# A retention and FFN layer on one core: the residual of the last four tiles added by TensorE, their sums kept in four banks

**Trace summary.** The page is one execution under the profiler, slowest core; times in us unless marked ns, Lnnn a source line. Parts: engine busy times, 40 slices in busy tenths (PEclk is TensorE's granted clock), DMA queues, the critical chain, the costliest instruction groups (busy, mean ns, idle before and its releaser), DMA issues.

```text
span 578.4 us, 14053 instructions
## 1 busy us (share of the span) xinstructions
PE 560.5 (97%) x4432; PEld 485.5 (84%) x4432; DVE 514.3 (89%) x1283; ACT 337.2 (58%) x818; POOL 228.6 (40%) x260
## 2 busy tenths in 40 slices
PE   7999999999999999999999999999999999999984
PEld 4788888888888888888888788889999999999984
DVE  7667878999999999999999899999999999888896
ACT  4455766776686676768667744434445545445342
POOL 3211121435334353533434224555654655644420
PEclk9999999999999999999999999999999999999988
DMA  6700110110111011011101000000010100000002
GB/s 209 227 34 29 56 47 12 56 54 22 33 54 45 9 54 54 7 47 54 38 17 36 20 19 1 1 0 2 1 38 1 38 20 19 19 19 19 19 19 92
DMA packets 24983, 22.32 MB, mean 39 GB/s; under 512 B 2025, under 2 KB 21874, under 8 KB 24946
## 3 DMA queue, kind: packets, MB, share of 16 engines
q1 hardware_dynamic: 24130, 20.27, 11.5%
q10 hardware_dynamic: 816, 1.57, 0.8%
HBM read 17.63 MB, written 4.20 MB: 38 GB/s over the span
## 4 chain that ended last, share of the span: by engine, by line
PE 84%; DVE 7%; issue 4%; POOL 3%; ACT 1%; DMA 1%; ACTq 0%; DVEq 0%; POOLq 0%
PE wide_banks L1364 57%; PE wide_banks L1435 9%; PE wide_banks L1412 4%; PE wide_banks L1552 3%; PE wide_banks L1423 3%; PE turn L1461 3%; PE turn L1398 2%; PE wide_banks L1448 2%; DVE shared L854 1%; POOL shared L1325 1%; PE turn L1561 1%; DVE shared L859 1%; DVE shared L676 1%; POOL shared L1330 1%; DMA x<-in_w_in 1%
## 5 line engine op out<-in xcount | busy, mean ns | idle before, releaser
L1330 POOL TENSOR_TENSOR shared<-shared,h_scale 128x704 f32<-128x704 bf16 x31 | 43.0, 1389 | 78.4 <-DVE shared L859 76.1
L1364 PE MATMUL wide_banks<-win_hi,x_hi 128*128 128x512 f32 x192 | 65.4, 422 | 3.6 <-DVE win_lo L937 1.8
L1435 PEld LDWEIGHTS wide_banks<-shared 128*128 128x128 f32 x512 | 62.0, 192 | 2.8
L461 ACT ACTIVATE shared<-opened,rstd 128x64 f32<-128x64 f32 x240 | 63.5, 339 | 1.0
L558 ACT ACTIVATE shared<-wide_banks 128x512 f32<-128x512 f32 x64 | 29.6, 462 | 53.7 <-PE wide_banks L1364 53.2
L1435 PE MATMUL wide_banks<-shared 128*128 128x64 f32 x512 | 60.6, 271 | 0.0
L1364 PE MATMUL wide_banks<-win_hi,x_lo 128*128 128x512 f32 x192 | 60.4, 396 | 0.0
L1364 PE MATMUL wide_banks<-win_lo,x_hi 128*128 128x512 f32 x192 | 60.3, 395 | 0.0
L1364 PE MATMUL wide_banks<-wgu_hi,xq_hi 128*128 128x512 f32 (+1 forms) x192 | 59.7, 392 | 0.6 <-DVE xq_lo L1067 0.6
L427 ACT ACTIVATE shared<-shared 128x704 bf16<-128x704 f32 x32 | 25.3, 791 | 54.6 <-POOL shared L1325 52.2
L1364 PE MATMUL wide_banks<-wgu_lo,xq_hi 128*128 128x512 f32 (+1 forms) x192 | 56.5, 375 | 0.0
(11 more groups left out here) (146 smaller groups left out, 1443.8 us busy)
## 6 DMA issues: line engine op xcount, KB each, us to landing
xf<-in_x_feat SPq DMA_DIRECT2D x32, 128.0 KB, 2.3
tab<-in_tables SPq DMA_DIRECT2D x16, 256.0 KB, 2.7
xt<-in_x_tok SPq DMA_DIRECT2D x32, 128.0 KB, 2.1
out<-x SPq DMA_DIRECT2D x32, 128.0 KB, 1.7
x<-in_w_in ACTq DMA_DIRECT2D x3, 512.0 KB, 5.4
w<-in_w_gu SPq DMA_DIRECT2D x1, 1408.0 KB, 8.8
w<-in_w_down SPq DMA_DIRECT2D x1, 704.0 KB, 10.2
wgu_lo<-pow_dram SPq DMA_DIRECT2D x1, 576.0 KB, 4.4
```

Of the source, the lines that this page charges most:

```text
L461: last = act.activation(gated[:, b, cols], opened[:, b, cols], ACT.Copy, scale=rstd[:, b, 1 + k:2 + k])
L1330: pool.tensor_tensor(over_blocks(hq[:, b]), over_blocks(h_steps[:, b]), spread(h_fp4["scale"][:, b]), ALU.mult).then_inc(h_fp4["ready"], 1)
L1364: last = pe.matmul(dst, lhs, rhs, start=k == 0, stop=k == len(parts) - 1)
L1435: last = pe.matmul(mixed[:, r, DV * at:DV * (at + 1)], ret[:, slot(k)], vs[:, b, DV * k:DV * (k + 1)], start=False, stop=k >= HEADS - 2, s ...
```

**Timings so far.**

- median of three executions: 580.38 us (580.29 to 581.14)
- the profiled execution: 580.19 us, span 578.4 us
- busy: TensorE, VectorE, ScalarE, GpSimd: 560.5, 514.3, 337.2, 228.6 us
- mean granted clock of TensorE: 0.994
- chain that ended last: TensorE 84%, VectorE 7%, issue 4%, GpSimd 3%

**Reference program.**

```python
# x: (2, 2048, 256) f32; 4096 tokens in all
x = _layernorm(x + retention(x))          # 8 heads, gated, with its own projections
xq = fp4_quant_dequant(x)                 # blocks of 16 along the features
h = silu(xq @ wq_gate.T) * (xq @ wq_up.T) # wq: weights through the same fp4 rounding, 256 -> 704
z = fp4_quant_dequant(h) @ wq_down.T      # 704 -> 256
out = _layernorm(x + z)                   # mean and variance over the 256 features
```

**Change tried.** For tiles 28 to 31 the residual is no longer added by VectorE. TensorE multiplies `x1` of the tile by the identity as the first product of the sum (`hold_x1`), and `down` adds its 18 products to that. The sums of tiles 28 to 31 lie in four different banks, of which two are banks of the gate and up products, and stay there: the statistics and the last normalisations (on ScalarE for 28 and 29, on VectorE for 30 and 31) read them from there. The identity product of tile 28 comes ahead of `down` of tile 28, the three others ahead of `turn_h` of tile 30. On VectorE the first four steps of the root chain of tiles 24 to 27 move from between `split_h` of tile 29 and the rounding of the h of tile 31 to behind `split_h` of tile 30; the next four come behind `split_h` of tile 31, and the statistics of tiles 28 and 29 move with them.

```diff
--- before.py
+++ after.py
@@ -305,6 +305,14 @@
         def z_of(b):
 
             return wide_banks[:, 5 + b, 0:DM]
+
+        def summed_on_pe(n):
+
+            return n >= TILES - QUAD
+
+        def z_at(n):
+
+            return proj[:, n - (TILES - 2), 0:DM] if n >= TILES - 2 else z_of(n % 2)
 
         def carried(n):
 
@@ -564,7 +572,7 @@
 
             def norm_out(n, slot, ready):
                 act.wait_ge(quad_ready, QUAD + ready)
-                act.activation(x1[:, n], x1[:, n], ACT.Identity, bias=quad["shift"][:, slot:slot + 1], scale=quad["rstd"][:, slot:slot + 1]).then_inc(out_ready, 1)
+                act.activation(x1[:, n], z_at(n) if summed_on_pe(n) else x1[:, n], ACT.Identity, bias=quad["shift"][:, slot:slot + 1], scale=quad["rstd"][:, slot:slot + 1]).then_inc(out_ready, 1)
 
             def norm_last_x1(n):
                 act.wait_ge(quad_ready, QUAD)
@@ -978,8 +986,11 @@
                 dve.tensor_tensor(x1[:, n], z_of(b), x1[:, n], ALU.add).then_inc(resid2_done, 1)
 
             def out_stats(n, slot):
-                dve.wait_ge(resid2_done, n + 1)
-                dve.bn_stats(stats2[:, slot], x1[:, n]).then_inc(stats2_done, 1)
+                if summed_on_pe(n):
+                    dve.wait_ge(z_done, n + 1)
+                else:
+                    dve.wait_ge(resid2_done, n + 1)
+                dve.bn_stats(stats2[:, slot], z_at(n) if summed_on_pe(n) else x1[:, n]).then_inc(stats2_done, 1)
 
             def quad_moments(last, slots):
                 if last < 0:
@@ -1130,11 +1141,6 @@
                         quad_fine_product(done, slots)
                     elif k == 3:
                         quad_shift(done, slots)
-                if n == TILES:
-                    quad_moments(n - 5, slots)
-                    quad_var(done, slots)
-                    quad_guess(done, slots)
-                    quad_square(done, slots)
                 if quant:
                     h_shift(n - 1, 1 - b)
                 if chain:
@@ -1179,21 +1185,22 @@
                 done = QUAD_STEPS * (TILES // QUAD - 1)
                 if n == TILES + 1:
                     split_h(TILES - 2, 0)
-                    add_out(TILES - 4, 0)
+                    quad_moments(TILES - 5, slots)
+                    quad_var(done, slots)
+                    quad_guess(done, slots)
+                    quad_square(done, slots)
                     out_stats(TILES - 4, 0)
+                elif n == TILES + 2:
+                    split_h(TILES - 1, 1)
                     quad_product(done, slots)
                     quad_fine(done, slots)
                     quad_fine_square(done, slots)
                     quad_fine_product(done, slots)
-                elif n == TILES + 2:
-                    add_out(TILES - 3, 1)
-                    split_h(TILES - 1, 1)
                     out_stats(TILES - 3, 1)
                     quad_poly(done, slots)
                     quad_root(done, slots, TILES - 2 * QUAD)
                     quad_shift(done, slots)
                 else:
-                    add_out(n - 5, 1 - b)
                     out_stats(n - 5, (n - 5) % QUAD)
                 if n == TILES + QUAD:
                     whole_chain(TILES - 1, done + QUAD_STEPS, slots, TILES - QUAD)
@@ -1202,7 +1209,7 @@
 
             def norm_last(n, slot):
                 dve.wait_ge(quad_ready, QUAD + TILES)
-                dve.tensor_scalar(x1[:, n], x1[:, n], quad["rstd"][:, slot:slot + 1], quad["shift"][:, slot:slot + 1],
+                dve.tensor_scalar(x1[:, n], z_at(n), quad["rstd"][:, slot:slot + 1], quad["shift"][:, slot:slot + 1],
                                   ALU.mult, ALU.add).then_inc(last_ready, 1)
 
             def h_to_unit(n, b):
@@ -1561,13 +1568,24 @@
                     last = pe.transpose(turn[:, P * c:P * (c + 1)], xq[:, b, P * c:P * (c + 1)], ident[:])
                 last.then_inc(xT_done, 1)
 
+            def hold_x1(n):
+                if n >= TILES - 2:
+                    pe.wait_ge(h_done, TILES)
+                else:
+                    pe.wait_ge(resid2_done, n - 1)
+                pe.matmul(z_at(n), ident[:], x1[:, n], start=True, stop=False, skip_group_check=True)
+
             def down(n, b):
                 pe.wait_ge(hT_lo_ready, n + 1)
-                need(pe, resid2_done, n - 1)
+                if not summed_on_pe(n):
+                    need(pe, resid2_done, n - 1)
                 if isinstance(n, int) and n == 1:
                     pe.wait_ge(resid_done, TILES)
-                accumulate(z_of(b), [(t[:, b, P * c:P * (c + 1)], w[:, c]) for t, w in
-                                     ((hT_hi, wdown_hi), (hT_hi, wdown_lo), (hT_lo, wdown_hi)) for c in range(FC)]).then_inc(z_done, 1)
+                parts = [(t[:, b, P * c:P * (c + 1)], w[:, c]) for t, w in
+                         ((hT_hi, wdown_hi), (hT_hi, wdown_lo), (hT_lo, wdown_hi)) for c in range(FC)]
+                for k, (lhs, rhs) in enumerate(parts):
+                    last = pe.matmul(z_at(n), lhs, rhs, start=k == 0 and not summed_on_pe(n), stop=k == len(parts) - 1, skip_group_check=True)
+                last.then_inc(z_done, 1)
 
             def ffn_body(n, k):
                 b = k % 2
@@ -1579,6 +1597,9 @@
                     project_out(TILES - LAG + n - 1)
                 if valid(n + 1) and n > 0:
                     turn_xq(n + 1, 1 - b)
+                if n == TILES + 1:
+                    for t in range(TILES - 3, TILES):
+                        hold_x1(t)
                 if valid(n - 3):
                     turn_h(n - 3, 1 - b)
                 if valid(n):
@@ -1590,6 +1611,8 @@
                     project_out(TILES - LAG)
                 if n in (1, 2):
                     turn_gated(TILES - LAG + n, (TILES - LAG + n) % 2)
+                if n == TILES:
+                    hold_x1(TILES - 4)
                 if valid(n - 4):
                     down(n - 4, b)
 
```

**Outcome.** Change in run time: -0.15%.

The kernel takes 579.59 us (median of 22 executions, 579.45 to 580.20) against 580.43 us (22 executions, 580.26 to 581.14): 0.84 us less, ratio 0.9985, 95% interval 0.9979 to 0.9990.

A forecast was written before the change was run, and what follows sets the result against it. With TensorE's pause filled and its clock up, VectorE was taken to limit the start of tile 31's transposes. Terms 0.8 + 0.45 + 0.1 = 1.35 us gave 579.05 us, range 578.4 to 580.2.

The forecast's parts named there:

- the first term: VectorE's queue loses about 0.8 us of root steps ahead of tile 30's split; transposes of tile 31 start 0.8 us earlier.
- The clock: Identity products fill TensorE's 2.09 us pause before tile 30's transposes, clock stays up, TensorE ready for tile 31 at 563.7.
- The price of an identity product: One identity product of 256 columns on TensorE: at most 0.75 us, probably 0.55; four of them 2.2 to 3.0 us.
- The second term: Behind the last projection, VectorE's addition before the statistics goes: 0.45 us.
- The third term: Reading sums from the banks changes the last normalisations by 0.1 to 0.2 us, thought to be to ScalarE's advantage.
- The moved root steps: On VectorE, the root steps moved behind the split of tile 30 fit into its later pauses; no size given.
- The way to slower: Clock falls, identity products take a microsecond each, tile 30's transposes start 1.9 us later, 0.45 back: 581.9 us; slower had 0.06.
- The fallen clock with nothing delayed: TensorE's clock falls despite the identity products but nothing is delayed: 579.9 us; no chance of its own given.
- the last seven microseconds of matrix work: The stretch where the change acts, TensorE and VectorE handing work to each other; TensorE runs without pause from 560.63 to 570.38.

**Why the prediction was right in direction and too large by 0.5 us.**

The prediction was 579.05 us, from 578.4 to 580.2, with a sum of 0.8 us for VectorE's shorter queue, 0.45 us for the last addition and 0.1 us for reading the banks, 1.35 us in all; measured were 579.59 us and 0.84 us. The time lies in the range, which was wide: its upper end is only 0.2 us below the kernel before. A gain of 1.16 us or more had the largest chance, 0.6, and did not come; no change had 0.34.

Times below are counted from the moment at which TensorE starts the transposes of tile 29, ahead of everything that the change touches. For each tile VectorE shifts h, rounds it and, once TensorE has transposed it, splits it; the split releases TensorE's next transposes.

**Main cause of the measured gain.** Two parts of nearly equal size add up. Behind the last projection VectorE no longer adds the residual before it takes the statistics, 0.45 us. And the transposes of tile 31 start 0.44 us earlier (9.16 us instead of 9.60), because four root steps no longer stand on VectorE ahead of the split of tile 30 that releases them. Up to the last stores the traces say 0.94 us, the timed executions 0.84. With the root steps put back and all else as in the changed kernel, the transposes started at 9.60 us as in the kernel before, the last root chain still started 0.45 us earlier, and the kernel took 580.26 us against 580.65: only the addition was left. With the root steps moved and nothing else, the transposes started at 9.16 us, but the last projection did not start earlier (12.47 against 12.44 us), because VectorE had the split of tile 31 behind two additions and eight root steps; that kernel took 580.78 us against 580.65. Putting that split ahead of the second addition did not help either (580.82 against 580.64 us): the last projection writes the bank that this addition reads, and waited for it. So in these runs the moved steps pay their 0.44 us only together with sums that TensorE completes in banks of their own; whether the separate banks would do without TensorE's part was not run.

**The step that failed: the size of the first term.** It was said that the root steps leave about 0.8 us of VectorE's queue ahead of the split of tile 30, and that the transposes of tile 31 start 0.8 us earlier. The shift of h did come 0.82 us earlier. The split came only 0.45 us earlier, because VectorE paused for 0.47 us, where 0.10 is usual, between the shift and the rounding of tile 31. The pause belongs to a place in VectorE's instruction stream: it stands in front of the 384th instruction, three times 128, behind another such pause near 435 us. In the kernel before, that place fell among small operations right behind the split of tile 29, and no pause shows there; taking the root steps out of the stream put the rounding there, with a wait for the end of the shift right ahead of it. With two waits more in the stream, on a semaphore that was full long before, the pause was gone, the transposes of tile 31 started at 8.80 us, and the kernel took 579.44 us against 580.65, 1.21 us less: the predicted first term, 0.8 us, and nearly the whole predicted sum.

That the place is one where VectorE's next instructions are brought in is a reading of mine that fits and is not proved. The page of the profile has, on a queue of the kind "instruction", packets of 8 KB (0.13 MB in 16):

```profile
q8 instruction: 21, 0.34, 0.3%
q14 instruction: 16, 0.13, 0.1%
```

One such packet of q14 starts 0.68 us behind the start of the rounding of tile 31 in the changed kernel and one 0.67 us behind that of the paused operation near 435 us. Where no pause shows, the packet falls into VectorE's split of tile 29, so that the engine is busy meanwhile: it starts at 560.14 us in the kernel before and at 560.62 us in the kernel with two waits more. The Trainium skill, "Runtime: NRT & Kernel Launch", section "Instruction fetch mechanics", says that each engine streams its instructions in through a DMA queue of its own, in blocks of 16 KiB, which it puts at 256 instructions, and that crossing into a new block is mostly hidden. By that size a block of 8 KB would hold 128 instructions, an estimate from the page's figures, and the pause does stand a multiple of 128 behind the one before. The packets of q8 have the page's size here (0.34 MB in 21), those of q14 half of it; no run shows which engines each queue serves. And the crossing was hidden in the kernel before, while in the changed one it cost 0.36 us of the critical path (transposes of tile 31 at 9.16 us instead of 8.80).

**The clock: read rightly, but its fall had cost nothing.** The prediction saw TensorE return at a granted clock of 0.50, the lower level, from a pause of 2.09 us, and expected the identity products to fill the pause, keep the clock up and make TensorE ready for tile 31 at about 563.7 us in the times of the kernel before. They did fill it (0.34 us idle were left), the clock was 1.00, and TensorE was ready at what is 563.6 us there. But in the profiled executions this brought nothing. The kernel before, profiled again, paused for 2.08 us, kept the clock at 1.00 and started the transposes of tile 31 at 9.59 us, against 9.60 at the lower level: at half clock TensorE was done with tile 29 at about the moment at which VectorE's split of tile 30 ended, and at full clock it waited 1.55 us for it. The changed kernel without the three products in the pause (tiles 29 to 31 without their residual) had TensorE idle for 1.65 us, the clock at 1.00, and took 579.80 us against 580.65, the same ratio of 0.9985 as the whole change. The Trainium skill, "TensorE: Matmul & The Clock Gate", section "Part 1: The HAM clock gate (the "warmup" mystery)", says that the number of products that run at the lower clock at a kernel's start differs from run to run of one kernel. The traces agree as far as durations tell: of the ten instructions of the first products in the kernel before, the median took 0.59 us in one profile and 1.06 us in the other. Behind the pause too the two profiles differ, with 0.50 and 1.00. What the filled pause protects against is left open: had the clock fallen in the changed kernel without it, TensorE would have been ready only at about 9.6 us, an estimate from the 4.55 us that it took at the lower level in the kernel before, and the 0.44 us would have been lost. No execution profiled here shows that case.

**The price of an identity product** was estimated at 0.55 us, at most 0.75. The product of tile 28 shortened TensorE's idle time by 0.44 us (2.09 to 1.65) and the three others by 1.31 us (1.65 to 0.34), 0.44 us each. The mean of 755 ns behind the estimate mixes instructions of 592 ns with up to 1219 ns for the slow ones in the first microseconds of the kernel.

**The second term, 0.45 us for the addition,** was right: the last root chain starts 0.46 us instead of 0.91 us behind the moment when VectorE takes the last sum. Statistics from a bank took 0.43 us, from SBUF 0.43 us in the same stretch.

**The third term, 0.1 to 0.2 us from reading the banks,** had the right sign and was too large: ScalarE's two normalisations took 1.02 us instead of 1.09, VectorE's two 0.99 instead of 0.73, which still ended no later than ScalarE's, and the last stores gained 0.04 us. The Trainium skill, "VectorE: DVE Perf Modes", section "The TRN2 errata — SBUF-src ops pay a fixed extra latency per instruction", has ScalarE faster from PSUM and VectorE slower; the trace agrees for the normalisations of both, and for VectorE's statistics it shows no difference.

**The moved root steps** fit into VectorE's later pauses, as was said: ahead of the split of tile 31 it still waited 0.63 us for ScalarE.

**The rivals.** The way to slower, identity products of a microsecond each and a fallen clock for 581.9 us (its terms, 1.9 us later and 0.45 us back, give 581.8), did not come: the three products in the pause took 1.46 us together, the transposes behind them started at 5.05 us as before, and TensorE still had 1.11 us to spare ahead of tile 31. The fallen clock with nothing delayed, 579.9 us, did not come in the profiled execution, whose clock was 1.00 throughout the stretch. One reading was loose: the stretch called the last seven microseconds of matrix work runs from 560.63 to 570.38 us and is nearly ten long.

**What to carry to other kernels.**

Before pricing an engine's idle time or its low clock, ask what it would wait for next if it were faster: here TensorE at half clock was ready at about the moment when the split that it needed ended, so the clock cost nothing. When work is taken from the queue ahead of a critical operation, follow the gain to the last operation of the kernel, for with shared banks and an in-order queue it can be taken back one step later. And a gain of a few tenths of a microsecond can be moved by as much by where the instructions come to lie in an engine's stream: compare pauses that end with nothing but the engine's own last operation, and try a filler or two.

**What the runs showed of the hardware that was not expected.**

- VectorE pauses for 0.35 to 0.38 us more than usual at a place that recurs after 128 instructions or a multiple of it, waits counted. Of the four such places from 435 to 563 us, the kernel before shows only the one near 435 us (0.38 us idle), the changed kernel that one and the last (0.47 us idle); at the others no pause shows. Both that show stand right behind a wait for the end of the operation ahead. On one chip, the changed kernel with two waits more, which has no pause at the last place, took 579.44 us (579.16 to 579.74), and the changed kernel without the three products in TensorE's pause, which has it and starts the transposes of tile 31 0.36 us later, 579.80 (579.61 to 580.14).
- TensorE's granted clock was 0.50 behind an idle time of 2.09 us in one profile, and stayed at 1.00 behind 1.65, 2.08, 2.08 and 2.09 us in four others, one of them of the same kernel.
- A plain f32 product of 128 x 128 by 256 columns is two instructions and takes 0.44 us of TensorE's time at full clock: three in a row shortened its idle time by 1.31 us.
